# Four rotary products in one instruction, and two running sums in one scan

**Profiler page.** How to read it: one execution, slowest core, us unless ns; L and a number is a source line. 1 busy time by engine, 2 the same in 40 slices (tenths; PEclk the granted TensorE clock), 3 DMA queues, 4 the chain that set the end, 5 groups by cost and what they waited for, 6 DMA issues and landing times.

```text
span 473.9 us, 11506 instructions
## 1 busy us (share of the span) xinstructions
PE 407.0 (86%) x3266; PEld 339.5 (72%) x3266; DVE 388.2 (82%) x1111; ACT 315.1 (66%) x829; POOL 323.4 (68%) x372
## 2 busy tenths in 40 slices
PE   3587999988979989899899757699999999999990
PEld 1265777766666667576577534599999999999990
DVE  2669899999999989999989985578777788786485
ACT  1077779877867877787688664675555555555484
POOL 4576766679879969979766545287787567666542
PEclk9999999999999989999999879899999999999997
DMA  6961000000000000000000060236544222227243
GB/s 156 236 174 28 19 16 3 17 7 20 25 7 19 26 13 14 25 12 14 25 13 19 19 202 19 56 92 208 145 116 103 77 76 69 76 71 271 82 154 116
DMA packets 33933, 33.66 MB, mean 71 GB/s; under 512 B 7036, under 2 KB 27680, under 8 KB 33744
## 3 DMA queue, kind: packets, MB, share of 16 engines
q1 hardware_dynamic: 27600, 22.39, 17.3%
q0 software_dynamic: 4320, 9.22, 5.8%
q10 hardware_dynamic: 1952, 1.32, 1.1%
HBM read 20.43 MB, written 12.48 MB: 69 GB/s over the span
## 4 chain that ended last, share of the span: by engine, by line
PE 46%; DVE 40%; ACT 7%; issue 5%; POOL 1%; ACTq 0%; DMA 0%; DVEq 0%; POOLq 0%
PE sa_ps L1592 14%; PE sa_ps L1602 7%; PE bank L1602 7%; DVE rz L1140 3%; DVE z L1130 3%; DVE wkT L894 2%; DVE z L1049 2%; PE bank L1583 2%; DVE mx L1170 2%; DVE z L1066 2%; DVE rot L1092 2%; PE bank L1440 2%; DVE st L885 2%; DVE rot L1093 2%; DVE Px L1100 2%
## 5 line engine op out<-in xcount | busy, mean ns | idle before, releaser
L736 ACT ACTIVATE work<-sa_ps,work 128x128 f32<-128x128 f32 x284 | 81.2, 369 | 55.4 <-PE sa_ps L1592 54.6
L484 POOL DMA_INDIRECT y_dram<-work,idxr x71 | 71.5, 1007 | 37.8 <-DVE idxr L1197 25.2
L390 POOL DMA_INDIRECT xe_dram<-xrow,slot x64 | 72.6, 1135 | 23.2 <-issue 13.2
L1592 PE MATMUL sa_ps<-work 128*128 128x128 f32 x568 | 77.5, 279 | 0.0
L1592 PEld LDWEIGHTS sa_ps<-work 128*128 128x128 f32 x568 | 68.8, 191 | 0.2 <-DVE work L1204 0.2
L1602 PE MATMUL sa_ps<-w2s,work 128*128 x288 | 38.3, 276 | 0.7 <-DVE work L1230 0.7
L1602 PE MATMUL bank<-w2s,work 128*128 x280 | 37.1, 275 | 0.0
L1602 PEld LDWEIGHTS sa_ps<-w2s,work 128*128 128x128 f32 x288 | 35.0, 192 | 0.9 <-issue 0.9
L1602 PEld LDWEIGHTS bank<-w2s,work 128*128 128x128 f32 x280 | 34.1, 192 | 0.0
L1376 PE MATMUL sa_ps<-Px,wvT 64*128 64x128 f32 (+1 forms) x256 | 28.1, 356 | 6.3 <-DVE Px L1100 6.1
L395 POOL TENSOR_SCALAR_AFFINE_SELECT A_sb<-A_sb 128x768 f32<-128x768 f32 (+1 forms) x32 | 19.9, 648 | 19.3 <-ACT A_sb L704 19.2
(11 more groups left out here) (289 smaller groups left out, 1133.1 us busy)
## 6 DMA issues: line engine op xcount, KB each, us to landing
work<-xe_dram SPq DMA_DIRECT2D x71, 69.5 KB
work<-in_w SPq DMA_DIRECT2D x1, 2048.0 KB, 11.0
outf<-outf_dram SPq DMA_DIRECT2D x1, 2048.0 KB
xrow<-y_dram SPq DMA_DIRECT2D x4, 512.0 KB, 5.4
out<-x_sb SPq DMA_DIRECT2D x7, 256.0 KB, 2.3
y_dram<-work,idxr POOLq DMA_INDIRECT x71
modb<-mod_dram SPq DMA_DIRECT2D x16, 64.0 KB, 3.0
xe_dram<-xrow,slot POOLq DMA_INDIRECT x64, 2.5
```

Of the source, the lines that this page charges most:

```text
L390: nc.gpsimd.indirect_dma_start(xe_dram, bass.IndirectOffsetOnAxis(slot[:, 4 * batch + column:4 * batch + column + 1], 0), xrow[:, tile, :] ...
L484: nc.gpsimd.indirect_dma_start(y_dram, bass.IndirectOffsetOnAxis(idxr[:, n % RING["scat"]:n % RING["scat"] + 1], 0), y[:, n % RING["scat"] ...
L736: last = nc.scalar.activation(hid[:, n % 2, c, :], up_bank[n % 2][:, c * P:(c + 1) * P], ACT.Gelu, bias=w1c[:, n % 3, FF + c:FF + c + 1])
L1592: last = mm(up_bank[n % 2][:, c * P:(c + 1) * P], w1c[:, n % 3, c * P:(c + 1) * P], xgT[:, n % 3, :], start=True, stop=True)
```

**Old kernel.**

| | before |
|---|---|
| median of three runs | 475.67 us (474.92 to 476.77) |
| profiled execution | 475.67 us, span 473.9 us |
| busy: PE, DVE, ACT, POOL | 407.0, 388.2, 315.1, 323.4 us |
| DVE instructions | 1111 |
| chain that ended last: PE, DVE, ACT, issue | 46%, 40%, 7%, 5% of the span |

**Task.**

```python
q = (x @ Wq).reshape(B, T, H, Dk); k = (x @ Wk).reshape(B, T, H, Dk)
q = _rope(q); k = _rope(k)           # [x1*cos - x2*sin, x2*cos + x1*sin]
...
wk = jnp.exp(sk)                     # B, H, T, M = 64 slots
zk = jnp.cumsum(wk, axis=2)
...
logits = jnp.einsum('bhts,bhsm->bhtm', S, wk) * scale / zk
...
wv = jnp.exp(sv)
zv = jnp.cumsum(wv, axis=2)
A = jnp.einsum('bhtm,bhsm->bhts', p / zv, wv)
```

**Change tried.** Banks 4 and 5 become one tensor `w_ps`, the two tables one tile `cs`, and the four products one instruction over 128 x 1024 in which the tables are repeated for q and k. The tile of ones becomes `carry`, 128 x 2 x 256, with a zero at the first column of its second half. A scan computes state = state * multiplier + value; with a zero multiplier at the seam, one scan over 512 columns gives both sums.

```diff
-        banks = [sa_ps[:, i, :] for i in range(3)] + [ctx.enter_context(nc.psum_tensor(f"bank{i}", [P, 512], F32))[:] for i in range(3, 8)]
+        bank3 = ctx.enter_context(nc.psum_tensor("bank3", [P, 512], F32))
+        w_ps = ctx.enter_context(nc.psum_tensor("w_ps", [P, 2, 512], F32))
+        bank6, bank7 = [ctx.enter_context(nc.psum_tensor(f"bank{i}", [P, 512], F32)) for i in (6, 7)]
+        banks = [sa_ps[:, i, :] for i in range(3)] + [bank3[:], w_ps[:, 0, :], w_ps[:, 1, :], bank6[:], bank7[:]]
...
-        cosT, sinT = sb("cosT", [P, T]), sb("sinT", [P, T])
+        cs = sb("cs", [P, 2, T])
...
-        ones = sb("ones", [P, T])
+        carry = sb("carry", [P, 2, T])
...
-            nc.vector.memset(ones[:], 1.0)
+            link(nc.vector.memset(carry[:], 1.0))
+            nc.vector.memset(carry[:, 1, 0:1], 0.0)
...
+            def running_sums(dst, w):
+
+                flat = [t.rearrange("p c t -> p (c t)") for t in (dst, carry[:], w)]
+                return nc.vector.tensor_tensor_scan(*flat, 0.0, ALU.mult, ALU.add)
...
-                    for pair in range(2):
-                        last = nc.vector.tensor_tensor_scan(z[:, b % 2, pair, :], ones[:], wkT[:, b % 2, pair, :], 0.0, ALU.mult, ALU.add)
-                    last.then_inc(S["zk_rdy"], 1)
+                    running_sums(z[:, b % 2, 0:2, :], wkT[:, b % 2, :, :]).then_inc(S["zk_rdy"], 1)
...
-                    for pair in range(2):
-                        last = nc.vector.tensor_tensor_scan(z[:, b % 2, 2 + pair, :], ones[:], wvT[:, b % 4, pair, :], 0.0, ALU.mult, ALU.add)
-                    last.then_inc(S["zv_rdy"], 1)
+                    running_sums(z[:, b % 2, 2:4, :], wvT[:, b % 4, :, :]).then_inc(S["zv_rdy"], 1)
...
-                    for n, bank in ((0, b4), (2, b5)):
-                        nc.vector.tensor_tensor(rot[:, b % 2, n, :], bank[:, 0:T], cosT[:], ALU.mult)
-                        last = nc.vector.tensor_tensor(rot[:, b % 2, n + 1, :], bank[:, T:2 * T], sinT[:], ALU.mult)
-                    last.then_inc(S["ropemul_rdy"], 1)
+                    nc.vector.tensor_tensor(rot[:, b % 2].rearrange("p (n two) t -> p n two t", two=2), w_ps[:].rearrange("p n (two t) -> p n two t", two=2),
+                                            cs[:].unsqueeze(1).broadcast_to([P, 2, 2, T]), ALU.mult).then_inc(S["ropemul_rdy"], 1)
```

More of the change, by code:

```diff
@@ L284, in _ @@
                     sp.dma_start(dv[:, :, half, :], sv[:, :, 1 - half, :]).then_inc(S["ld_qk"], 16)
-            for dst, name in ((Wv, "Wv"), (Wg, "Wg"), (Wo, "Wo"), (cosT, "cosT"), (sinT, "sinT"), (routw, "router_w")):
+            for dst, name in ((Wv, "Wv"), (Wg, "Wg"), (Wo, "Wo"), (cs[:, 0, :], "cosT"), (cs[:, 1, :], "sinT"), (routw, "router_w")):
                 sp.dma_start(dst[:], inp[name]).then_inc(S["ld_w"], 16)
@@ L950, in early_table @@
                 link(nc.vector.tensor_copy(ntile[:, 0:v], count_i[:]))
-                link(nc.vector.tensor_tensor_scan(tend[:, 0:v], ones[0:1, 0:v], ntile[:, 0:v], 0.0, ALU.mult, ALU.add))
+                link(nc.vector.tensor_tensor_scan(tend[:, 0:v], carry[0:1, 0, 0:v], ntile[:, 0:v], 0.0, ALU.mult, ALU.add))
                 link(nc.vector.tensor_scalar(tend[:, 0:v], tend[:, 0:v], float(NA), None, ALU.min))
@@ L986, in late_step @@
                     link(nc.vector.tensor_tensor(ntile[:], ending[:], first[:, 0:2 * NE], ALU.subtract))
-                    nc.vector.tensor_tensor_scan(tend[:], ones[0:1, 0:2 * NE], ntile[:], 0.0, ALU.mult, ALU.add)
+                    nc.vector.tensor_tensor_scan(tend[:], carry[0:1, 0, 0:2 * NE], ntile[:], 0.0, ALU.mult, ALU.add)
                     link(nc.vector.scalar_tensor_tensor(out=jump[:], in0=first[:, 1:2 * NE + 1], scalar=float(REGION // P), in1=ending[:], op0=ALU.add, op1=ALU.subtract))
```

**Outcome.** New time over old: 1.0072, so slower.

The changed kernel takes 482.4 us (median of 18 runs, 476.2 to 486.0), the kernel before 477.9 us (18 runs, 474.9 to 481.2). The ratio is 1.0072, 95% interval 1.0045 to 1.0099: some 3.4 us slower, where 4 us less were forecast. The ratio leaves out the six slow runs of the changed kernel, those over 1.5% above its fastest; the medians of all runs lie 4.5 us apart.

What follows compares the result with a forecast made beforehand. The prediction took VectorE to bound the attention half: 0.31 us saved a round made 5 us over sixteen rounds, less a fifth 4 us. It expected 471.7 us, with a range of 468.5 to 475.8 us.

Steps and rivals of the forecast that it cites:

- VectorE, busy to 90% or more, bounds the attention half, so a shorter VectorE round is a shorter round.: Attention half, roughly the first 270 us: VectorE bounds it, so any gain must come from its sixteen rounds getting shorter.
- a fifth off for rounds in which TensorE or ScalarE answers last: Attention half: allowance for rounds where another engine finishes last, cutting the gain from 5 us to 4 us.
- Four rotary products of 1.32 us become one that holds the engine some 0.19 us less.: VectorE, attention half: the joined product takes about 1.2 us and frees the engine some 0.19 us sooner.
- Passed on to the end at four fifths.: Attention half: of 5 us saved on VectorE over sixteen rounds, a fifth is taken off, leaving 4 us.
- Joined scans take 1.2 us, and the slowing of the short ones stays.: VectorE, attention half: a joined scan takes 1.2 us, two short ones 1.27 us undisturbed; the occasional slowing remains.
- Signals to the consumers come no later.: Attention half: consumers' signals are not delayed, as each was given only after the last instruction of its group.
- The expert half is not touched.: Expert half, behind the attention half: bound by TensorE and not touched by the change.
- The rival, long instructions that run slower by themselves,: VectorE: joined product 1.7 us, joined scans 1.5, round 0.7 us longer, kernel 483 us; slower by over 0.5%: chance 0.10.
- A round loses 0.31 us.: VectorE, attention half: five instructions fewer a round, 3 x 0.06 + 2 x 0.06 = 0.31 us.

**Why the prediction was wrong.**

The main cause: GpSimd, which the forecast left out, holds the attention half up. Its instructions and VectorE's wait for each other: what was cut from VectorE's rounds came back as waiting for GpSimd, and the joined scans, which hold GpSimd's instructions up for longer (one from 0.72 to 1.55 us), made it later still. Every second round (a step of the pipeline) also chooses the experts of two sequences. With TensorE's clock held by extra products in both kernels, the joined scans alone shortened the plain rounds late in the attention half from 15.80 to 15.37 us, but lengthened these routing rounds from 17.58 to 18.6 us. Two pairs of rounds took 67.97 us instead of 66.77, and GpSimd's busy time in them rose from 57.8 to 63.3 us. The chain that ended last, traced from 104 to 257 us, held some 74 us of GpSimd's instructions with the joined scans and none in the kernel before. With the joined rotary products alone the two pairs took 66.77 us, as before. The attention half grew by 1.5 us with both joins, where 4 us less were forecast.

That is a third of the loss: with the clock held, the change made the kernel 4.8 us slower (472.1 to 476.8 us). Another 2.4 us lie in the first layer of the expert half, which TensorE went through at a granted clock of 0.86 in its first 12 us instead of 1.00; about 1 us of it is that fall, the rest is open. The remaining 0.8 us lie ahead of the first round, where kernels with the change differ by more among themselves (43.2 to 45.2 us).

Point by point:

- *VectorE, busy to 90% or more, bounds the attention half, so a shorter VectorE round is a shorter round.* This step failed: it held in the plain rounds, 0.43 us shorter with the scans joined, and not in the routing rounds, 1.0 us longer. The rows that it went by do not show it either: the slices were at 90% in 17 of the first 23, and the 40% of the chain are a share of the whole span. VectorE's busy time holds its waits for GpSimd: in the kernel before, a clip of 128 x 512 took between 0.41 and 1.68 us, which could be read from the trace ahead of the change. With the change, a scan of 72 columns took 1.88 us instead of 0.31. The forecast took a fifth off for rounds in which TensorE or ScalarE answers last, and nothing for GpSimd.
- *Four rotary products of 1.32 us become one that holds the engine some 0.19 us less.* Right: 1.13 us. *Passed on to the end at four fifths.* Wrong: with this join alone, the fifteen rounds together took 0.6 us less (244.1 instead of 244.7 us), all won in the early ones. Late in the half, the clip behind the product grew from 0.69 to 0.88 us, as it ends 0.16 us after an addition on GpSimd either way.
- *Joined scans take 1.2 us, and the slowing of the short ones stays.* The size was right where nothing disturbs it (1.21 us), the rest wrong: the slowing moved. Of two short scans one took up to 1.14 us instead of 0.66, so GpSimd seems to get in between them; against the long one it waits, 0.5 us more for its normalization and 0.8 us more for its squares in one plain round, and comes late into the next one, where VectorE's scan of the chosen experts and TensorE wait for it. With that small scan put off, the instruction in its place waited instead, and those rounds still took 18.4 us.
- *Signals to the consumers come no later.* True for the rotary products and the sums, and beside the point: what lost was GpSimd, held up beside VectorE's instructions, and no semaphore shows that.
- *The expert half is not touched.* Its code isn't, but its first layer took 141.4 to 142.1 us in all seven profiles with the change or a half of it, against 138.7 to 139.8 in three of the kernel before, with the products, with the mask earlier or with neither. In those seven the clock was 0.86 to 0.88 in its first 12 us. The places of the tiles are not the cause: with them put back it was 141.6 us. As one execution of the kernel before, with an unused tile, showed a clock of 0.76 and 143.0 us too, and one with GpSimd's mask earlier 0.88 and 139.8 us, the change is not needed for such an entrance, and that it causes this loss is not shown. With the rotary products alone, this layer is the whole loss: it took 2.7 us more, in a profiled execution that took 1.8 us more.
- *The rival, long instructions that run slower by themselves,* did not come about: 1.22 us for the product, 1.21 us for a scan, and where the second scan averaged 1.47 us, the two short ones before it had averaged 1.61. That the 483 us named for it lie near the measured 482.4 is chance.
- *A round loses 0.31 us.* The terms add up to 0.30; this is of no weight.

The Trainium skill, on the page "SBUF — State Buffer", section "Who interferes with whom", says that a VectorE instruction with two inputs in SBUF contends with a GpSimd instruction that reads SBUF, and that the one that starts first keeps the shared ports for its whole instruction. The trace agrees: GpSimd's squares, 0.72 us in the kernel before, took 1.55 us when they started 0.46 us into a joined scan of 1.60 us. By that rule a joined instruction makes the longest wait of the other engine longer, and that was the case here. One row fits it less well: the small scan of the chosen experts began 0.47 us before GpSimd's mask, while a scatter of GpSimd's still ran, and yet ended 0.16 us after the mask.

The clock in the attention half, 0.93 on average between 104 and 257 us in the first profile of the changed kernel against 0.98, looked like the cause and was not: with it held at full there in both kernels, the difference was 4.8 us, no smaller than the 4.5 us between the medians without the extra products. In the changed kernel without them, the chain that ended last holds none of GpSimd's instructions from 104 to 257 us; it runs through VectorE, with its waits for GpSimd, and TensorE. The plain rounds there took 15.1 us instead of 15.8, the routing rounds 20.2 to 21.4 instead of 17.5 or 19.1.

**What to carry to other kernels.**

A busy engine is not yet the one that bounds: look at the shortest and the longest time of its instructions of one shape, and where they differ by a factor of two or four, ask what runs on the engine that shares its way to the memory. Joining four products saved some 0.06 us for each instruction that went (1.32 to 1.13 us), but a join takes away the places where the neighbour gets in; where that neighbour is nearly full too (here 57.8 of 66.8 us), it pays for the join, which is judged by whole rounds, of each kind, and not by the engine's own sum. Before a shorter instruction is credited, find the next wait behind it: here it was a clip 0.6 us later, which gave all of it back in the late rounds.

**What the runs showed of the hardware.**

TensorE's pauses in the routing rounds cost time beyond their own length: three products of 128 x 256 without use, in every second round, made the kernel before 5.3 us faster (477.4 to 472.1 us). Its granted clock then stayed at the upper of its two levels from 104 to 257 us (1.00, where the profile without them has 0.98), and its four runs spread from 471.6 to 472.9 us, where 25 runs without the products went from 474 to 480.

A low clock at one place was followed by a greater loss than the fall itself: the changed kernel with the clock held, which entered the expert half at 0.86, was 1 us behind after 24 us and 2 us after 136 us, and one kernel that entered at 0.76 was 2 and 4 us behind, though the clock stood at 1.00 after the first 12 us. One that entered at 0.88, the kernel before with GpSimd's mask earlier, ended the layer only 0.8 us behind. What passes the delay on was not found.
